# One step numbering over all query tiles, and side work cut into pieces, in an attention kernel on Trainium2

## The chip, the cores and the metric

The kernel runs on one core of a Trainium2 chip. What counts is the device time of one execution in microseconds (us), taken as the median over runs of the same compiled program. Engines are named as in the profile: PE (TensorE), DVE (VectorE), ACT (ScalarE), POOL (GpSimd) and SP (SyncE, which only issues transfers here).

## What is computed

Cut to what matters (B = 2, H = 16, DH = 64, DIM = 512, n = 2048, float32 throughout):

```python
xn = layernorm(x, g_in)
q = (xn @ Wq).reshape(b, n, H, DH).transpose(0, 2, 1, 3) * scale
k, v = split(xn @ Wkv)                      # one head of keys and values, shared by all 16
k = concat([null_k, k]); v = concat([null_v, v])
sim = einsum('bhid,bjd->bhij', q, k) + bias  # bias: (16, 2048, 2048), its own column for the null key
sim = where(causal, neg, sim); sim = where(mask, sim, neg)
out = einsum('bhij,bjd->bhid', softmax(sim), v)
return x + layernorm(out.reshape(b, n, 1024) @ Wo, g_out)
```

## The kernel before, in words

**Tiles, rows, blocks.** The 2048 queries are cut into 16 tiles t of 128. A tile has 32 rows; a *row* is one head of one batch entry, 128 queries against the (t+1) x 128 keys that the causal mask leaves. Keys go in blocks of 128, up to four blocks in a *group* (`GROUP`), so a row of tile t has G = 1 group (t < 4), 2 (t < 8), 3 (t < 12) or 4. Float32 precision is had from fp16 pairs: every operand has a high half and a low half, and a product takes three matmuls (high x high, high x low, low x high).

**A step** is one group of one row. PE does three things in it (loop `turn` of the tensor block, L753):

- `turn_p` (L687): transposes of the group that comes three steps later (`AHEAD = 3`), up to four 128x128 transposes from `ps` (the exponentials, float32 in SBUF) into a slot of the PSUM tensor `tp`, which has four slots (`TP = 4`) used in turn. Each use of a slot is a *unit* with a number; unit n waits until unit n-4 is read (`unit`, L610).
- `scores` (L672): two matmuls for a score chunk of up to 512 keys, 13 steps ahead at G = 3 and 16 at G = 4, into one of two slots of `sp`. It waits until DVE has read the chunk two before.
- `times_v` (L700): for each block three matmuls with v, 64 columns wide, into `op`. It waits for the low half of its own group.

ACT takes a transposed group out of PSUM as its high half `pth` (`p_high`, L835, the helper line L781), and takes the exponentials of a whole row (`exp`, L817, L831), with a short instruction ahead of it for tiles 8 to 15 (L828). DVE adds the bias to a score chunk and keeps the running maximum (`add_bias`, L1127, the instruction at L1152), and forms the low half `ptl` (`p_low`, L1156, the helper line L941). Each DVE instruction of L1152 but a row's first reads the maximum that the one before it wrote, and waits for it.

**Groups that the DMA turns.** In tiles 8 to 15 (`TURN_FROM = 8`) the first four blocks of each row are not transposed by PE. POOL splits them into halves `hl` (`split`, L545: a CAST, L554, and a subtraction, L555), SP issues a transposing DMA `pt<-hl` (L400), and the row's last step multiplies `pt` with v.

**Side units.** Beside a tile's steps runs work of other tiles, listed in `BESIDE`: for tile t+1 two x units (4 transposes), eight q units, one k and one v unit (12, 12 and 24 matmuls); for tile t-1 four att units (4 transposes) and four out units (24 matmuls, the product with Wo). Each one takes the next slot of the same ring `tp`, is issued by PE in one go after `times_v` of some step, is read by ACT (high half), then by DVE (low half or moments). `beside` spreads them over the tile's steps by `COST`.

**Tile ends.** Every engine runs `tile_loop` (L332) for each tile. `first` issues the tile's first three transposed groups (PE), their high halves (ACT) and low halves (DVE); the last three steps of a tile have no transposes to issue (`here`, L313). Scores do cross the end (`look_ahead`, L341). The first two rows' exponentials of a tile stand near the end of the one before (`first_exps`, `next_exps`).

```python
def first():                                # PE, once per tile
    for f in range(AHEAD):
        turn_p(t, 0, f)
        scores(t, 0, scored(t) + f)
def turn(it):                               # PE, four times per tile
    for f in range(BODY * len(groups(t))):
        if here(it, f + AHEAD, t):
            turn_p(t, it, f + AHEAD)
        ahead(f)                            # scores
        times_v(t, it, f)
        for tile, kind, i in units_beside(t, it, f):
            other(tile, kind, i)
```

Of the kernel before, what the change touches and what calls it, by code (L numbers as in the profile page):

```python
# [6 lines left out]
F32 = mybir.dt.float32  # L7
# [17 lines left out]
P = 128  # L25
DH = 64
GROUP = 4
CHUNK = GROUP * P
EXP = 2 * CHUNK
AHEAD = 3  # L30
SCORES_AHEAD = 2
TP = 4
BODY = 8
TURN_FROM = 8
HALVES = 3
# [9 lines left out]
def cond_attention(nc, x, bias, cond, mask, g_in, null_bias, wq, wkv, wo, g_out, out):  # L45
# [11 lines left out]
    with ExitStack() as ctx:  # L57
# [75 lines left out]
        sp = ctx.enter_context(nc.psum_tensor("sp", [P, 2, CHUNK], F32))  # L133
# [31 lines left out]
        unit_free = sem("unit_free")  # L165
        scores_full = sem("scores_full")
# [29 lines left out]
        def blocks(t):  # L196
            return t + 1

        def groups(t):

            return [range(g, min(g + GROUP, t + 1)) for g in range(0, t + 1, GROUP)]

        def chunk(t, ck, width=CHUNK):

            return ck * width, min((ck + 1) * width, (t + 1) * P)

# [4 lines left out]
        def exps(t):  # L211

            return 1 if turned(t) else -(-(t + 1) * P // EXP)

        def lead(t):

            return 2 if len(groups(t)) == 1 or turned(t) else 1

        def scored(t):

            G = len(groups(t))
            return 3 * G + 1 if turned(t) else min(2 * G + SCORES_AHEAD, 3 * G + 1)

        def group_here(t, at):

            return (at + 1) % len(groups(t)) if turned(t) else at
# [5 lines left out]
        def on_pe(t, at):  # L232

            return not (turned(t) and group_here(t, at) == 0)

        def bias_slots(t):
            return 4 if 4 * (t + 1) * P <= 2 * N else 2

        def edge_lead(t):

            return {1: 10, 2: 6}.get(len(groups(t)), 4)
# [5 lines left out]

# [6 lines left out]
        COST = {"x": 4, "q": 12, "k": 12, "v": 10, "att": 4, "out": 24}  # L254
# [5 lines left out]


        number = {(0, *u): n for n, u in enumerate(PROLOGUE)}
        unit_of, pe_group, pe_step, turned_row, turned_step = {}, {}, [], {}, []
        beside, group_at, exp_at, bias_at = {}, {}, {}, {}
        u, ngroup, nexp = len(PROLOGUE), 0, 0
        uses = [0] * 4
        for t in range(QT):
            G = len(groups(t))
            beside[t] = []
            group_at[t], exp_at[t], bias_at[t] = ngroup, nexp, list(uses)  # L270
# [4 lines left out]
            start_at = 0 if t + 1 < QT else 3 * BODY * G // 2  # L275
            end_at, total, before = STEPS * G - AHEAD - scored(t) - 1, sum(COST[e[1]] for e in theirs), 0
            for e in theirs:
                beside[t].append((start_at + before * (end_at - start_at) // total, e))
                before += COST[e[1]]
            for f in range(-AHEAD, STEPS * G):  # L280
                if f + AHEAD < STEPS * G:
                    if on_pe(t, (f + AHEAD) % G):
                        unit_of[t, f + AHEAD] = u
                        pe_group[t, f + AHEAD] = len(pe_step)
                        pe_step.append(ngroup + f + AHEAD)
                        u += 1
                    else:
                        turned_row[t, (f + AHEAD) // G] = len(turned_step)
                        turned_step.append(ngroup + f + AHEAD)
                for at, e in beside[t]:  # L290
                    if at == f:
                        number[e] = u
                        u += 1
            ngroup += STEPS * G
            nexp += STEPS * exps(t)
            for k in range(bias_slots(t)):
                uses[k] += H // bias_slots(t)
        for n, e in enumerate(EPILOGUE):
            number[(QT - 1, *e)] = u + n

# [946 lines left out]
```

## Time and profile before

| what | us |
|---|---|
| median of 3 runs | 2021.9 (2020.02 to 2026.28) |
| the profiled execution, own time | 2029.59 |
| its span, first to last instruction | 2027.8 |
| PE busy / DVE busy / ACT busy / POOL busy | 1769.5 / 1651.8 / 1391.6 / 891.0 |
| mean granted TensorE clock | 0.979 of full |

The profile names a group of instructions by source line, engine, operation and tiles (out<-in). Matmuls are pipelined: a record lasts longer than the distance to the next one, so the start-to-start distance is what one costs, and PE busy is not PE at its peak. A tile's stretch runs here from its first matmul into `op` to the next tile's. Tile 0 begins at 77.20 us, tile 4 at 320.90, tile 8 at 739.20, tile 12 at 1297.34 and tile 15 at 1830.7; its last product ends at 1993.8, and the last tile's att and out units follow.

### The profile page before, as it was taken

How to read it: one execution, taken by the hardware profiler on the slowest of the kernel's cores; microseconds unless marked ns; L12 is line 12 of the kernel's file. 1: busy time of each engine (PE TensorE's matmuls, PEld its weight loads, DVE VectorE, ACT ScalarE, POOL GpSimd, SP SyncE). 2: the span in 40 equal slices, each digit the busy share in tenths (PEclk: the TensorE clock that was granted, in tenths of full speed). 3: DMA queues.
4: the chain of work that ended last, by engine and by line, in shares of the span. 5: the costliest groups of instructions: out<-in, count | busy, mean ns of one | idle time of the engine just before them, and what ended most of it. 6: DMA issues, size and time to landing. Idle time of an engine off the chain costs nothing.

```text
span 2027.8 us, 60418 instructions
## 1 busy us (share of the span) xinstructions
PE 1769.5 (87%) x22976; PEld 1408.6 (69%) x22976; DVE 1651.8 (81%) x4353; ACT 1391.6 (69%) x3085; POOL 891.0 (44%) x1264
## 2 busy tenths in 40 slices
PE   0688998889999988889898989899899989999996
PEld 0567787777787866667676667677677767776775
DVE  6787888788888878878887887888888888888884
ACT  1476777676767767776776776676676677767773
POOL 4054333232313146666564654545444454445443
PEclk9899999999999999999999999999999999999998
DMA  3123233232323238668797796667568556666662
GB/s 119 34 74 87 72 98 96 68 100 81 99 86 109 71 99 185 152 154 173 150 167 149 151 158 152 143 162 135 137 131 171 140 127 162 141 155 144 160 131 48
DMA packets 324736, 251.97 MB, mean 124 GB/s; under 512 B 276193, under 2 KB 282849, under 8 KB 321378
## 3 DMA queue, kind: packets, MB, share of 16 engines
q1 hardware_dynamic: 322448, 239.39, 50.5%
q10 hardware_dynamic: 2002, 8.73, 2.5%
q8 instruction: 184, 3.01, 0.6%
q14 instruction: 102, 0.84, 0.1%
HBM read 164.18 MB, written 8.39 MB: 85 GB/s over the span
## 4 chain that ended last, share of the span: by engine, by line
PE 50%; DVE 21%; issue 14%; ACT 10%; DMA 3%; POOL 1%; DVEq 1%; ACTq 0%; POOLq 0%
PE tp L617 17%; DVE ps L1152 12%; PE tp L696 10%; PE sp L682 7%; PE sp L684 6%; ACT pth L781 4%; PE op L721 3%; PE op L725 3%; PE op L723 3%; ACT ps L831 3%; DVE ptl L941 3%; DMA pt<-hl 2%; ACT qa L781 1%; DVE qa L941 1%; PE tp L660 1%
## 5 line engine op out<-in xcount | busy, mean ns | idle before, releaser
L781 ACT ACTIVATE pth<-tp 128x512 f16<-128x512 f32 (+3 forms) x1024 | 512.5, 512 | 228.4 <-PE tp L696 224.0
L941 DVE SCALAR_TENSOR_TENSOR ptl<-tp,pth 128x512 f16<-128x512 f32 (+3 forms) x1024 | 600.6, 587 | 64.3 <-ACT pth L781 61.8
L696 PE MATMUL tp<-ident,ps 128*128 128x128 f32 x3328 | 562.8, 283 | 20.4 <-ACT ps L831 18.8
L682 PE MATMUL sp<-k,qa 128*128 128x512 f16 (+3 forms) x1280 | 451.5, 353 | 117.4 <-DVE rowmin L1152 109.8
L1152 DVE CUSTOM_DVE_ANT_0 ps<-sp,bs,rowmin 128x512 f32<-128x512 f32 (+3 forms) x768 | 494.9, 644 | 62.3 <-DVE rowmin L1152 36.3
L684 PE MATMUL sp<-k,qb 65*128 65x512 f16 (+3 forms) x1280 | 451.7, 353 | 0.0
L831 ACT ACTIVATE ps<-ps,lifted 128x1152 f32<-128x1152 f32 (+7 forms) x256 | 417.4, 1630 | 8.3
L721 PE MATMUL op<-v,pth 128*128 128x64 f16 x3328 | 401.6, 194 | 9.5 <-DVE ptl L941 9.3
L725 PE MATMUL op<-v,ptl 128*128 128x64 f16 x3328 | 399.1, 193 | 0.0
L723 PE MATMUL op<-v,pth 128*128 128x64 f16 x3328 | 398.4, 193 | 0.0
L696 PEld LDWEIGHTS tp<-ident,ps 128*128 128x128 f32 x3328 | 369.8, 143 | 36.2 <-issue 15.6
L554 POOL CAST hl<-ps 128x512 f16<-128x512 f32 x256 | 156.5, 611 | 528.6 <-ACT ps L831 511.0
L721 PEld LDWEIGHTS op<-v,pth 128*128 128x128 f16 x3328 | 313.1, 99 | 105.0 <-DVE ptl L941 12.6
L1152 DVE CUSTOM_DVE_ANT_0 ps<-sp,bs,nsn 128x512 f32<-128x512 f32 (+3 forms) x512 | 354.9, 694 | 17.9 <-PE sp L684 5.7
L723 PEld LDWEIGHTS op<-v,pth 128*128 128x128 f16 x3328 | 303.9, 98 | 94.0 <-issue 2.7
L555 POOL TENSOR_TENSOR hl<-ps,hl 128x512 f16<-128x512 f32 x256 | 296.9, 1160 | 21.1
L725 PEld LDWEIGHTS op<-v,ptl 128*128 128x128 f16 x3328 | 300.9, 98 | 0.0
L682 PEld LDWEIGHTS sp<-k,qa 128*128 128x128 f16 x1280 | 126.8, 99 | 176.6 <-DVE rowmin L1152 157.0
L831 ACT ACTIVATE ps<-ps,rowmin 128x128 f32<-128x128 f32 (+7 forms) x256 | 197.8, 773 | 6.0 <-DVE rowmin L1152 5.9
L617 PE MATMUL tp<-xth,wqh 128*128 128x256 f16 x512 | 144.1, 281 | 46.3 <-DVE wql L941 21.0
L941 DVE SCALAR_TENSOR_TENSOR qa<-tp,qa 64x256 f16<-64x256 f32 x256 | 108.3, 423 | 80.5 <-ACT qa L781 77.2
L781 ACT ACTIVATE qa<-tp 64x256 f16<-64x256 f32 x256 | 96.9, 378 | 111.8 <-PE tp L617 109.4
(129 smaller groups left out, 3194.0 us busy)
## 6 DMA issues: line engine op xcount, KB each, us to landing
bs<-in_fside_16xSxS SPq DMA_DIRECT2D x16, 1024.0 KB, 5.4
bs<-in_fside_16xSxS SPq DMA_DIRECT2D x16, 960.0 KB, 5.4
bs<-in_fside_16xSxS SPq DMA_DIRECT2D x16, 896.0 KB, 5.0
bs<-in_fside_16xSxS SPq DMA_DIRECT2D x16, 832.0 KB, 4.9
bs<-in_fside_16xSxS SPq DMA_DIRECT2D x16, 768.0 KB, 4.9
bs<-in_fside_16xSxS SPq DMA_DIRECT2D x16, 704.0 KB, 5.2
bs<-in_fside_16xSxS SPq DMA_DIRECT2D x16, 640.0 KB, 4.5
bs<-in_fside_16xSxS SPq DMA_DIRECT2D x16, 576.0 KB, 4.3
```

What stands on the lines that cost most here:

```text
L555: nc.gpsimd.tensor_tensor(low, p, high, ALU.subtract).then_inc(split_ready, 1)
L617: ins = nc.tensor.matmul(dst, a, m, start=i == 0, stop=i == len(pairs) - 1, skip_group_check=True)
L682: nc.tensor.matmul(dst, qa[:, t % 2, h, j % 2, :], k1[:, j % 2, a:e], start=True, stop=False, skip_group_check=True)
L684: nc.tensor.matmul(dst, qb[0:DH + 1, t % 2, h, j % 2, :], k2[0:DH + 1, j % 2, a:e], start=False, stop=True, skip_group_check=True).then_in ...
L696: ins = nc.tensor.transpose(tp[:, slot_of(t, it, f), i * P:(i + 1) * P], ps[:, j % ROWS, kb * P:(kb + 1) * P], ident[:, :])
L721: nc.tensor.matmul(dst, ph[:, a], v[:, kb, j % 2, 0, :], start=at == 0 and i == 0, stop=False, skip_group_check=True)
L723: nc.tensor.matmul(dst, ph[:, a], v[:, kb, j % 2, 1, :], start=False, stop=False, skip_group_check=True)
L725: ins = nc.tensor.matmul(dst, pl[:, a], v[:, kb, j % 2, 0, :], start=False, stop=last and kb == groups(t)[g][-1], skip_group_check=True)
L781: return nc.scalar.activation(dst, src, ACT.Copy, scale=scale)
L831: nc.scalar.activation(ps[:, j % ROWS, a:e], ps[:, j % ROWS, a:e], ACT.Exp, bias=most, scale=-1.0, accum_out=rsum[:, t % 2, c, j % 2, span ...
L941: return nc.vector.scalar_tensor_tensor(out=dst, in0=src, scalar=scale, in1=hi_half, op0=ALU.mult, op1=ALU.subtract)
L1152: nc.vector.tensor_tensor_reduce(ps[:, j % ROWS, a:e], sp[:, f % 2, 0:e - a], bias_row(t, j // 2, a, e), -1.0, least, ALU.add, ALU.min, ro ...
```

## The change

1. **One numbering.** `steps` lists all (row, group) pairs of all tiles. Every engine has one loop over it, and all that ran ahead within a tile now runs ahead over the tile's end. `first`, `tile_loop`, `look_ahead`, `first_exps`, `next_exps` are gone.
2. **Side units** from tile 4 on (`APART_FROM = 4`): each is cut into pieces of matmuls laid over consecutive steps, and they share one slot of `tp` of their own (slot 3) with their own semaphores; a unit's first piece waits until DVE has read the unit before it (`side_free`). The transposed groups keep the other three slots (`APART = TP - 1`). Between two units one step is left free where there is room. In tile 15 they start at row 10 (before: row 12), and in all tiles end at row 30 (before: about row 28).
3. **Low halves:** from tile 4 on DVE forms the low half of step s+2 in step s (before: s+3), after the bias addition.
4. **Exponentials:** ACT issues the exponentials of a row 5 steps (G = 3) or 6 steps (G = 4) ahead of its high halves, before 6 and 8: 1.67 and 1.5 rows instead of 2. For G = 1 and 2 the place is the same.
5. **Small:** scores one step later at G = 3; `take_o` of ACT one step later than the end of its quad of rows, never right behind it; `COST` of v 24 instead of 10.

POOL's and SP's instructions stand in the same order before and after, with waits on the same events.

```diff
+        def exp_ahead(t):
+            return {1: 2, 2: 2, 3: 5, 4: 6}[per_row(t)]
+        def scores_ahead(t):
+            return 4.0 if per_row(t) == 1 else 3.25
...
+                room = max(1, start_at + before * (end_at - start_at) // total - at - 1)
+                for k in range(room):
+                    if k * cost // room < (k + 1) * cost // room:
+                        beside[at + k].append((e, k * cost // room, (k + 1) * cost // room))
...
             def unit(n):
-                if n >= TP:
-                    eng.wait_ge(unit_free, n - TP + 1)
+                if n < apart_unit:
+                    if n >= TP:
+                        eng.wait_ge(unit_free, n - TP + 1)
+                else:
+                    eng.wait_ge(unit_free, max(n - APART, apart_unit - 1) + 1)
...
-            def other(t, kind, i):
+            def other(t, kind, i, lo, hi):
                 n = number[t, kind, i]
-                dst = tp[:, n % TP, :]
-                unit(n)
+                dst = tp[:, side_slot(t, kind, i), :]
+                if lo == 0:
+                    if (t, kind, i) not in apart:
+                        unit(n)
+                    elif n == 0:
+                        eng.wait_ge(unit_free, apart_unit)
+                    else:
+                        eng.wait_ge(side_free, n)
...
+            for step in range(BEGIN, len(steps)):
+                if step + AHEAD in pe_group:
+                    turn_p(step + AHEAD)
+                for q in pieces_at[step]:
+                    if pieces[q][0] % STEPS == 0 and pieces[q][1] == 0:
+                        queries_ready(tile_of(pieces[q][0]))
+                    scores(q)
+                if step >= 0:
+                    times_v(step)
+                for (t, kind, i), lo, hi in beside[step]:
+                    other(t, kind, i, lo, hi)
...
+                while next_row < ROWS_ALL and first_step[next_row] <= ahead:
+                    exp(next_row)
+                    next_row += 1
...
+                while next_low < len(steps) and next_low <= step + (
+                        AHEAD if tile_of(row) < APART_FROM else LOW_AHEAD):
+                    if on_pe(next_low):
+                        p_low(next_low)
+                    next_low += 1
```

**The order at three places.** First, PE at the end of tile 11 and the start of tile 12 (`tp<-ident,ps` are transposes, `sp<-k,qa` and `sp<-k,qb` scores, `op<-v` products). Before, behind the last product of tile 11:

```order
L725 MATMUL op<-v,pt 128x64
L696 MATMUL tp<-ident,ps 128x128 x4
L682 MATMUL sp<-k,qa 128x512
L684 MATMUL sp<-k,qb 128x512
L696 MATMUL tp<-ident,ps 128x128 x4
L682 MATMUL sp<-k,qa 128x512
L684 MATMUL sp<-k,qb 128x512
L696 MATMUL tp<-ident,ps 128x128
L682 MATMUL sp<-k,qa 128x128
L684 MATMUL sp<-k,qb 128x128
L682 MATMUL sp<-k,qa 128x512
L684 MATMUL sp<-k,qb 128x512
```

Now, around the third group of tile 12's first row:

```order
L753 MATMUL op<-v,ptl 128x64
L725 MATMUL tp<-ident,ps 128x128
L713 MATMUL sp<-k,qa 128x128
L715 MATMUL sp<-k,qb 128x128
L749 MATMUL op<-v,pt 128x64
```

Before, three groups are transposed behind one another with no product between them, and tile 12's first product comes behind them. Now the third of these groups (one block wide) stands ahead of the last step of tile 11, the products `op<-v,pt`.

Second, PE at a q unit of tile 13 that runs in tile 12. Before, where the unit begins:

```order
L725 MATMUL op<-v,ptl 128x64
L617 MATMUL tp<-xth,wqh 128x256
L617 MATMUL tp<-xtl,wqh 128x256
L617 MATMUL tp<-xth,wql 128x256
L617 MATMUL tp<-xth,wqh 128x256
L617 MATMUL tp<-xtl,wqh 128x256
```

Now, one of its pieces:

```order
L753 MATMUL op<-v,ptl 128x64
L637 MATMUL tp<-xth,wqh 128x256
L637 MATMUL tp<-xtl,wqh 128x256
L637 MATMUL tp<-xth,wql 128x256
L725 MATMUL tp<-ident,ps 128x128 x4
L713 MATMUL sp<-k,qa 128x512
```

Before, twelve of the L617 rows stand in one run; now three, and the next transposes follow.

Third, ACT in tile 12 (`pth` are high halves of groups, `lifted` and `ps` belong to the exponentials, `xth` and `qa` are side units). Before:

```order
L781 ACTIVATE pth<-tp 128x512
L828 ACTIVATE lifted<-rowmin,powers 128x1
L831 ACTIVATE ps,rsum<-ps,lifted 128x1664
L781 ACTIVATE pth<-tp 128x512
L781 ACTIVATE pth<-tp 128x128
```

Now:

```order
L793 ACTIVATE pth<-tp 128x512 x2
L793 ACTIVATE pth<-tp 128x128
L836 ACTIVATE lifted<-rowmin,powers 128x1
L839 ACTIVATE ps,rsum<-ps,lifted 128x1664
L793 ACTIVATE qa<-tp 64x256 x2
```

The exponentials stood behind the first of a row's three high halves; now they stand behind the third, where the next step is one that the DMA has turned and that needs no high half.

## Rows read from the trace of the kernel before

**Rows 1.** The page: busy time of each engine, and the longest chain by engine

```profile
PE 1769.5 (87%) x22976; PEld 1408.6 (69%) x22976; DVE 1651.8 (81%) x4353; ACT 1391.6 (69%) x3085; POOL 891.0 (44%) x1264
...
PE 50%; DVE 21%; issue 14%; ACT 10%; DMA 3%; POOL 1%; DVEq 1%; ACTq 0%; POOLq 0%
```

**Rows 2.** Windows: tiles 0-3, 4-7, 8-11, 12-14, 15; then tile 12

```profile
core 0: us, PE busy (x) PEld busy (x) DVE busy (x) ACT busy (x) POOL busy (x), PEclk, DMA share, GB/s
77.20:320.90 243.70, 213.20 (x2445) 177.53 (x2443) 197.03 (x562) 176.44 (x567) 95.96 (x179) 0.96 0.28 78
320.90:739.20 418.30, 380.73 (x4859) 314.60 (x4857) 354.49 (x949) 303.05 (x710) 112.09 (x194) 1.00 0.29 88
739.20:1297.30 558.10, 496.45 (x6647) 388.72 (x6646) 450.19 (x1206) 394.37 (x833) 328.82 (x434) 0.98 0.77 158
1297.30:1830.70 533.40, 483.93 (x6522) 378.25 (x6521) 445.55 (x1178) 374.15 (x720) 245.53 (x322) 0.99 0.64 144
1830.70:1993.80 163.10, 156.34 (x2243) 119.41 (x2241) 142.70 (x337) 121.53 (x206) 76.62 (x99) 1.00 0.65 140
1297.30:1470.10 172.80, 151.49 (x2046) 118.12 (x2045) 141.11 (x394) 117.72 (x240) 82.05 (x108) 0.99 0.65 143
```

**Rows 3.** Windows: four rows at tile 11's end, nine in tile 6, eleven in 15

```profile
1283.00:1305.66 22.66, 18.34 (x231) 14.01 (x229) 17.75 (x49) 14.02 (x28) 12.04 (x17) 0.92 0.58 134
523.85:553.93 30.08, 29.24 (x375) 24.44 (x373) 27.04 (x70) 23.89 (x56) 4.98 (x10) 1.00 0.40 130
1835.75:1889.97 54.22, 53.26 (x749) 38.73 (x748) 50.89 (x123) 43.07 (x71) 30.85 (x40) 1.00 0.81 177
```

**Rows 4.** DVE's groups of instructions in tiles 8 to 15 (739.2 to 1993.8)

```profile
L1152 DVE CUSTOM_DVE_ANT_0 ps<-sp,bs,rowmin 128x512 f32<-128x512 f32 (+3 forms) x632 | 421.0, 666 | 59.8 <-DVE rowmin L1152 35.7 <-PE sp L684 20.3 <-issue 0.5
L941 DVE SCALAR_TENSOR_TENSOR ptl<-tp,pth 128x512 f16<-128x512 f32 (+3 forms) x638 | 387.4, 607 | 53.6 <-ACT pth L781 51.4
...
L941 DVE SCALAR_TENSOR_TENSOR qa<-tp,qa 64x256 f16<-64x256 f32 x112 | 47.4, 423 | 43.3 <-ACT qa L781 41.9
...
L1116 DVE BATCH_NORM_STATS2 yhalf<-tp 128x6 f32<-128x256 f32 x32 | 13.8, 432 | 44.4 <-ACT y L781 44.4
```

**Rows 5.** Timeline of PE inside tile 12: start, duration, instruction, idle before it

```profile
1361.39 0.19 PE L721 MATMUL op<-v,pth 128*128 128x64 f16 x1
...
1361.74 0.63 PE L696 MATMUL tp<-ident,ps 128*128 128x128 f32 x4
1362.21 0.38 PE L682 MATMUL sp<-k,qa 128*128 128x512 f16 x1
...
1362.64 0.19 PE L721 MATMUL op<-v,pth 128*128 128x64 f16 x1
...
1364.06 0.39 PE L682 MATMUL sp<-k,qa 128*128 128x512 f16 x1 [0.55 <-DVE rowmin L1152]
```

**Rows 6.** Timeline of DVE at the end of tile 11

```profile
1292.88 0.69 DVE L941 SCALAR_TENSOR_TENSOR ptl<-tp,pth 128x512 f16<-128x512 f32 x1 [0.55 <-ACT pth L781]
...
1295.36 0.69 DVE L941 SCALAR_TENSOR_TENSOR ptl<-tp,pth 128x512 f16<-128x512 f32 x1 [1.11 <-ACT pth L781]
...
1299.75 0.69 DVE L941 SCALAR_TENSOR_TENSOR xtl<-tp,xth 128x512 f16<-128x512 f32 x1 [0.88 <-ACT xth L781]
```

**Rows 7.** The longest chain: one out unit, 24 matmuls in a run

```profile
1896.67 2.78 PE tp L617 x24
```

**Rows 8.** The page: ACT's and DVE's half of a q unit, two of each per unit

```profile
L941 DVE SCALAR_TENSOR_TENSOR qa<-tp,qa 64x256 f16<-64x256 f32 x256 | 108.3, 423 | 80.5 <-ACT qa L781 77.2
L781 ACT ACTIVATE qa<-tp 64x256 f16<-64x256 f32 x256 | 96.9, 378 | 111.8 <-PE tp L617 109.4
```

**Rows 9.** The transposing DMA (L400): time from issue to landing

```profile
DMA to landing us min/median/max: 3.0/4.3/17.8
```

**Rows 10.** Waits of the whole trace: in total, times, longest

```profile
POOL hl L554 <- DMA pt<-hl: 16.7, 4, 9.1
...
PE op L721 <- DMA pt<-hl: 10.8, 2, 6.6
```

More of the change, by code:

```diff
@@ new lines, in cond_attention @@
+        BEGIN = -AHEAD - 1
+        pieces_at = {step: [] for step in range(BEGIN, len(steps))}
+        piece = 0
+        for step in range(BEGIN, len(steps)):
+            row, at = steps[min(max(step + AHEAD, 0), len(steps) - 1)]
+            done = row + (at + 1) / per_row(tile_of(row)) if step > BEGIN else 0
+            while piece < len(pieces):
+                theirs = pieces[piece][0]
+                part = (pieces[piece][1] // CHUNK + 1) / len(row_adds[theirs])
+                if theirs >= int(done) + ROWS or theirs + part > done + scores_ahead(tile_of(row)):
+                    break
+                pieces_at[step].append(piece)
+                piece += 1
@@ L251, in cond_attention @@
+        assert piece == len(pieces)
         BESIDE = [("x", 0), ("x", 1)] + [("q", i) for i in range(8)] + [
@@ L262, in cond_attention @@
         number = {(0, *u): n for n, u in enumerate(PROLOGUE)}
[L263 to L266, printed above, removed]
+        apart = set()
+        unit_of, beside = {}, {step: [] for step in range(BEGIN, len(steps))}
+        units, sides = len(PROLOGUE), 0
         for t in range(QT):
-            G = len(groups(t))
-            beside[t] = []
-            group_at[t], exp_at[t], bias_at[t] = ngroup, nexp, list(uses)
             theirs = ([(t + 1, *e) for e in PROLOGUE] if t + 1 < QT else []) + (
@@ L280, in cond_attention @@
[L280 to L293, printed above, removed]
@@ new lines, in cond_attention @@
+                for k in range(room):
+                    if k * cost // room < (k + 1) * cost // room:
+                        beside[at + k].append((e, k * cost // room, (k + 1) * cost // room))
+        for step in range(-AHEAD, len(steps)):
+            if step + AHEAD in pe_group:
+                if step + AHEAD >= first_step[STEPS * APART_FROM] and APART_FROM not in unit_of:
+                    unit_of[APART_FROM] = units
+                unit_of["p", step + AHEAD] = units
+                units += 1
+            for e, lo, hi in beside[step]:
+                if e not in apart:
+                    number[e] = units
+                    units += 1
@@ L1215, in _ @@
-                tile_loop(eng, t, first, turn)
+                    if t == 0 and r < 2 * BODY and r % 2 == 1:
+                        if r < BODY:
+                            wo_maxes(r // 2)
+                        else:
+                            wo_low(r % BODY // 2)
+                for e, lo, hi in beside[step]:
+                    if hi == COST[e[1]]:
+                        other(*e)
             norm_y(QT - 2)
```

553 lines of the change are left out of this document (258 added, 295 removed).

## The prediction

> **What bounds the kernel now.** I read the page first [rows 1]. No engine is full: PE is busy for 87% of the span, DVE for 81%, ACT for 69%, and the longest chain changes hands all the time (PE 50%, DVE 21%, ACT 10%, 14% issue). That is the picture of a pipeline whose stages wait for each other in turn, not of one that a single engine bounds. Then I cut the span by tiles [rows 2]. DVE's share is 81% in tiles 0-3, 85% in 4-7, 81% in 8-11, 84% in 12-14 and 87% in tile 15.
>
> PE's real load needs the distance from start to start, since its records overlap. Inside a step of tile 12 [rows 5] four transposes take 0.47 us (1361.74 to 1362.21), a pair of score matmuls 0.43 (1362.21 to 1362.64) and twelve products 0.35 (1361.39 to 1361.74). A matmul of a side unit takes 0.11 (24 in 2.78, [rows 7]). A row of tile 12 has 13 blocks: three full score chunks and a short one (1.40 us), 39 products (1.13) and nine transposes (about 1.1), 3.6 in all; the side units bring 204 matmuls of 0.11 and some short ones per tile, about 26 us or 0.8 us per row. That makes 4.4 us per row. The tile's 32 rows took 172.8 us, 5.40 per row [rows 2], and DVE's 141.1 us of work are again 4.4 per row. So two engines each have about 82% of a row's time to do, and both wait.
>
> Where they wait is the next view, DVE's groups in tiles 8 to 15 [rows 4]. Over 1254.6 us of span it has 1038.4 us of work [rows 2] and 216 us of idle time: 35.7 behind its own running maximum (nothing in the change touches that), 51.4 behind ACT's high halves, 20.3 behind scores, and 41.9 + 44.4 = 86.3 behind ACT's reading of q and out units, which itself waits for PE to finish 12 or 24 matmuls in one go. PE mirrors it: 0.55 us idle behind DVE at 1364.06 [rows 5].
>
> Two stretches show how dense it can get [rows 3]. Nine rows inside tile 6, seven of them with a q unit: PE 29.24 of 30.08 us, DVE 27.04, which is 90%. Eleven rows of tile 15 without side units: DVE 50.89 of 54.22, 94%. A tile's end shows the opposite: four rows around the end of tile 11 take 22.66 us with DVE at 78%, and the granted clock averages 0.92 of full, so a part of them ran at 1.2 GHz instead of 2.4.
>
> **The change part by part.**
>
> *One numbering.* At a tile's end the transposes stop three steps early, and three groups are then transposed with no product between. DVE waits 0.55, 1.11 and 0.88 us there [rows 6] with the first x unit in the way. Its four rows took 22.66 us [rows 3]. Four at tile 12's mean of 5.40 are 21.6, and three of them belong to tile 11 with 12 blocks for 13, which makes 20.3; at the density that I come to below, 90%, it is 4.9 per row of tile 12 and 18.4 for the four. So an end costs 2.4 to 4.3 us too many, and 15 ends 35 to 65 us. The bias transfer of tile 8 will still be late, since its two wide slots are free only when tile 7 is through; I leave that end as it is.
>
> *Side units in pieces.* The number of matmuls stays. What goes is DVE's 86 us behind them [rows 4], but not all: DVE still waits for ACT's half of each unit.
>
> *Low halves a step later, exponentials half a row later.* The order on ACT puts 2 us of exponentials where no high half is due. This is aimed at the 51.4 us behind ACT. No instruction is added, and PE asks for the low half only at its own product, one step later than DVE now makes it.
>
> *Small parts.* Scores later by a step at G = 3, `take_o` later, another `COST` for v: nothing, covered by scores that are still over three rows ahead. If that cover went, it would show as DVE behind scores, 20.3 us now [rows 4]. POOL and SP keep their order; nothing is moved past their queues.
>
> These parts share the same idle time, so adding them would count it twice. I take the sum by density instead. In tiles 8 to 15 DVE at the 90% of the tile 6 stretch gives 1038.4 / 0.90 = 1154 us, against 1254.6: **-101**. Why 90 and not 94: the 94% stretch has no side units, and PE's own load in tiles 12 to 15 is nearly as large as DVE's. In tiles 4 to 7, 354.5 / 0.90 = 394 against 418.3: **-24**. In tiles 0 to 3 units stay whole, and only three ends go, at 4 us each, the upper part of that: **-12**. The ends are contained in the first two numbers. Sum -137: 2027.8 becomes about 1891 us of span, 1892.6 with the 1.8 us around it (2029.59 for the profiled execution). That execution was 7.7 us slower than the median of the runs, so the forecast is **1885 us**.
>
> Bounds. The small end: only the ends go, and at the least that they cost, -35, 2021.9 - 35 = 1987; something given back takes it to 2000. The large end: tiles 8 to 15 at 94% (1105, -150), tiles 4 to 7 at 94% too (377, -41), ends of tiles 0 to 3 at 4.3 us (-13), 1818. I take the middle by the stretch that has side units in it.
>
> A rule that speaks against the change: the Trainium skill's "Perfetto Trace Analysis", section "Matmuls", says that independent matmul groups should rotate through different PSUM banks, so that their evacuation overlaps the next group's matmuls. Here all side units now share one bank, and groups have three instead of four. If the rule decides, it is the second rival below. Another rule, in "Trainium Kernel Development and Optimization", section "Performance Expectations", takes PE's distance from its peak from the busy share of LDWEIGHTS and not from matmuls; here that is 69% [rows 1], where my distances give 82% for tile 12. By the rule PE would not be a limit at all, which is the third rival's case.
>
> **The rivals.**
>
> 1. *Only the ends.* The engines stay coupled: DVE must wait for ACT's high half of a side unit either way, so pieces give nothing and only tile ends shrink, 35 to 65 us. Against it: 86 us of DVE's idle time follow on runs of matmuls. It gives 1957 to 1987, 1972 us in the middle.
> 2. *The single side slot, slower.* Before, a side unit waited for a slot used four units earlier; now its first piece waits until DVE has read the unit just before. From PE's last matmul that takes 2 x 378 ns on ACT and 2 x 423 ns on DVE for a q unit [rows 8], 1.6 us, plus whatever stands ahead in both queues (0.69 us for a low half [rows 6], 0.67 for a bias chunk [rows 4]). The free step between two units gives two steps of 1.25 us [rows 5] plus pieces, about 3 us. If queues make the release later than that, PE stands still with transposes and scores behind the waiting matmul, and ACT and DVE starve. It decides from 137 / 228 = 0.60 us on average over the 228 units of tiles 4 to 15 (20 in each but the last, 8 there): beyond that the gain is gone. At 0.8 us each it is +182 - 137 = +45, 2067 us. For it: x and att units lie one step apart, with no step between. Against: they are 6 of 20.
> 3. *Better than forecast.* DVE alone bounds tiles 8 to 15 at 94%: 1105 us instead of 1154, 49 less, 1836; with the other tiles below 1825.
> 4. *No change.* The groups that the DMA turns become the wait. Exponentials come half a row (2.7 us) later; split and transfer follow (4.3 us in the median, up to 17.8 [rows 9]). PE waited for them only twice, 10.8 us in all, POOL 16.7 in four waits [rows 10]. It takes ten times as many long landings to eat 100 us; then the time is 2000 to 2028.
>
> **How the numbers follow.** Forecast with its own spread, 1825 to 1940: 0.64. Only ends or little more, 1940 to 2000: 0.16. Below 1825: 0.03. Rival 4: 0.02 for 2000 to 2016 and 0.05 within 0.3%. Slower by the side slot: 0.10. A measurement of this kernel can tell 0.3%, 6 us, from no change. The range 1825 to 2000 leaves out 0.03 + 0.02 + 0.05 + 0.10 = 0.20. Faster: 0.64 + 0.16 + 0.03 + 0.02 = 0.85; same 0.05; slower 0.10.
>
> **What would show it.** In the profile after: each tile's windows with DVE at 88 to 92%; at the end of tile 11 no idle time over 0.5 us on DVE, and a granted clock of 1.00 there; in DVE's groups of tiles 8 to 15 idle time of out moments and q halves at a third of 86 us, and that behind `pth` below 15 us. Wrong by rival 2: side matmuls (L637 then) with much idle time before them, ended by DVE's side instructions. Wrong by rival 4: `op<-pt` behind the DMA by tens of us. Wrong by rival 1: DVE near 84% inside tiles, with clean ends.

## The result and the profile after

The changed kernel takes 2009.7 us in the median of 5 runs (2006.1 to 2014.1), the one before 2021.9: a ratio of 0.9937, with a 95% interval of 0.9912 to 0.9963. It is faster, by 12 us, where 137 were forecast. The profiled execution has a span of 2012.2 us, 15.6 less than the one of before.

First the windows of the changed kernel, for tiles 0-3, 4-7, 8-11, 12-14, 15 and what follows tile 15. They answer to [rows 2].

```profile
core 0: us, PE busy (x) PEld busy (x) DVE busy (x) ACT busy (x) POOL busy (x), PEclk, DMA share, GB/s
77.20:315.60 238.40, 206.84 (x2445) 175.78 (x2443) 196.93 (x564) 174.73 (x566) 95.37 (x178) 0.97 0.29 81
315.60:747.30 431.70, 390.10 (x4857) 315.64 (x4854) 362.25 (x946) 304.78 (x707) 109.33 (x191) 0.98 0.28 85
747.30:1301.80 554.50, 495.29 (x6649) 385.11 (x6648) 451.00 (x1205) 398.21 (x834) 330.24 (x437) 0.97 0.73 159
1301.80:1809.70 507.90, 478.73 (x6521) 363.02 (x6520) 443.82 (x1180) 384.44 (x721) 244.76 (x322) 1.00 0.61 151
1809.70:1969.70 160.00, 153.63 (x2242) 118.89 (x2242) 144.28 (x338) 124.84 (x212) 78.15 (x102) 0.99 0.63 145
1969.70:2012.20 42.50, 21.00 (x112) 14.13 (x112) 9.76 (x19) 4.36 (x10) 9.47 (x11) 0.70 0.11 37
```

The 15.6 us of the two profiled spans are a balance. Against [rows 2] tiles 0-3 became 5.3 us shorter, 8-11 3.6, 12-14 25.5 and 15 3.1. Tiles 4-7 became 13.4 us *longer*, and the stretch behind tile 15 grew from 34.0 (2027.8 less 1993.8) to 42.5. DVE's work is what it was within about 1%, except in tiles 4-7 (362.25 for 354.49 us). Its share is 81% in tiles 8-11, as before, and 87% in 12-14, where it was 84%; 84% in tiles 4-7 is no more than the 85% before.

Next DVE's groups in tiles 8 to 15 of the changed kernel (747.3 to 1969.7), against [rows 4].

```profile
L1141 DVE CUSTOM_DVE_ANT_0 ps<-sp,bs,rowmin 128x512 f32<-128x512 f32 (+3 forms) x633 | 421.5, 666 | 91.9 <-PE sp L715 70.2 <-DVE rowmin L1141 17.3 <-issue 0.6
L928 DVE SCALAR_TENSOR_TENSOR ptl<-tp,pth 128x512 f16<-128x512 f32 (+3 forms) x639 | 386.1, 605 | 3.6 <-ACT pth L793 3.3
L1141 DVE CUSTOM_DVE_ANT_0 ps<-sp,bs,nsn 128x512 f32<-128x512 f32 x252 | 187.4, 744 | 27.5 <-issue 23.2 <-PE sp L715 2.4
...
L928 DVE SCALAR_TENSOR_TENSOR qa<-tp,qa 64x256 f16<-64x256 f32 x112 | 47.4, 423 | 29.3 <-ACT qa L793 27.8
...
L1103 DVE BATCH_NORM_STATS2 yhalf<-tp 128x6 f32<-128x256 f32 x32 | 13.7, 427 | 9.5 <-ACT y L793 9.4
```

The waits that the change was aimed at did go: behind ACT's high halves 51.4 us became 3.3, behind q and out units 86.3 became 37.2. But scores, which cost DVE 20.3 us, now cost it 70.2, and a row's first bias addition (`nsn`) has 27.5 us of idle time before it, where it had 1.8; for most of it the profile names no releaser. Both groups of bias additions together wait 119.4 us instead of 61.6. DVE waits as before, for another reason: PE comes late. In tiles 8-15 it was idle for 216 us of 1254.6 and is now idle for 183 of 1222.4. So the next view is PE's groups in tiles 4 to 15 of the changed kernel (315.6 to 1969.7).

```profile
L637 PE MATMUL tp<-woh,ath 128*128 128x256 f16 x384 | 105.8, 276 | 23.1 <-DVE atl L928 22.6 <-DVE yhalf L1103 0.2
...
L637 PE MATMUL tp<-xth,wqh 128*128 128x256 f16 x352 | 98.4, 279 | 21.8 <-DVE qa L928 17.3 <-DVE xtl L928 4.0
L691 PE MATMUL tp<-ident,att 128*128 128x128 f32 x192 | 31.4, 284 | 5.8 <-DVE qa L928 3.6 <-DVE yhalf L1103 0.8 <-DVE k L928 0.8
...
L656 PE MATMUL tp<-ident,xin 128*128 128x128 f32 x88 | 15.0, 295 | 24.6 <-DVE xtl L928 24.6
```

PE stands 75 us before these four kinds of side units (with the k and v units, 86). Before an x unit, and behind `qa`, it waits for the single slot, until DVE has read the unit before. Behind `atl` it is often the slot and the operand at once: an out unit multiplies att's low half. Such operand waits were there before the change, 12.1 us behind `xtl` and 8.9 behind `atl` in tiles 4 to 15. What had been far larger was another wait: before, PE stood 101.3 us in front of scores, now it stands 24.1. So the waits in front of side units mostly take the place of others; in all, PE was idle for 156 us of tiles 4 to 15 and is idle for 136. While PE stands, the transposes and scores queued behind the waiting matmul don't go out either. The worst place is the first row of each tile. Here is PE's timeline at the start of tile 6 of the changed kernel, and below it DVE's.

```profile
518.39 0.66 PE L656 MATMUL tp<-ident,xin 128*128 128x128 f32 x4 [2.79 <-DVE xtl L928]
518.88 0.60 PE L725 MATMUL tp<-ident,ps 128*128 128x128 f32 x4
...
521.03 0.42 PE L637 MATMUL tp<-xth,wql 128*128 128x256 f16 x1
521.25 0.42 PE L637 MATMUL tp<-xth,wqh 128*128 128x256 f16 x1
```

```profile
516.31 1.42 DVE L1053 TENSOR_SCALAR y<-y,yst 128x512 f32<-128x512 f32 x2
517.65 0.68 DVE L928 SCALAR_TENSOR_TENSOR xtl<-tp,xth 128x512 f16<-128x512 f32 x1
519.71 0.69 DVE L928 SCALAR_TENSOR_TENSOR xtl<-tp,xth 128x512 f16<-128x512 f32 x1 [1.38 <-ACT xth L793]
```

The two x units fall into the same step here (4 of 252 matmuls' room in 60 steps is less than one step). The second waits 2.79 us for the first to leave the single slot, with both `norm_y` instructions (`y<-y,yst`) ahead of that low half in DVE's queue. Then DVE runs dry for 1.38 us. The four transposes right behind the wait still come at full speed, 0.49 us to the next group (518.39 to 518.88). The side matmuls from 521.03 to 521.25 are 0.22 us apart, twice the usual 0.11: from 519.4 to 522.7 the granted clock is 0.50, which is 1.2 GHz. Windows of the changed kernel, for three rows inside tile 12, then for the first rows of tiles 6 and 12:

```profile
1432.92:1447.09 14.17, 14.17 (x194) 10.59 (x194) 11.90 (x35) 9.36 (x19) 6.96 (x10) 1.00 0.42 105
514.61:522.98 8.37, 5.58 (x48) 4.17 (x47) 5.64 (x13) 4.19 (x12) 6.47 (x8) 0.80 0.17 53
1301.81:1309.38 7.57, 5.36 (x67) 3.93 (x67) 6.86 (x16) 5.20 (x12) 1.81 (x2) 1.00 0.65 175
```

The first row of tile 6 takes 8.37 us with a granted clock of 0.80, where the next takes 2.83 with as many q matmuls (but without the two x units). Before the change that first row took 6.1. At tile 12 the drained end of [rows 3] did go away: the last row of tile 11 and the first of tile 12 took 8.35 and 8.32 us before and take 3.01 and 7.57 now, at a clock of 1.00, with a longest idle time of 0.71 us on DVE in that first row.

In the three rows inside tile 12 PE's records leave no gap at all in 14.17 us, 4.72 a row. That doesn't mean that PE never waits there, since a record lasts longer than the distance to the next one and covers a short wait. The timeline of the weight loads (PEld) shows it, here with PE's of the same moment:

```profile
1437.31 0.38 PE L715 MATMUL sp<-k,qb 65*128 65x512 f16 x1
1437.68 0.20 PE L749 MATMUL op<-v,pth 128*128 128x64 f16 x1
```

```profile
1437.68 0.10 PEld L749 LDWEIGHTS op<-v,pth 128*128 128x128 f16 x1 [0.49 <-DVE ptl L928]
```

From this score matmul to the product behind it there are 0.37 us, where there are usually 0.22. At six places in the three rows a distance is longer than usual in this way, by 0.75 us in all. Without that a row takes 4.47 us.

The stretch behind tile 15, on PE's timeline of the changed kernel:

```profile
1975.45 1.11 PE L691 MATMUL tp<-ident,att 128*128 128x128 f32 x4 [1.41 <-DVE atl L928]
...
1984.29 0.66 PE L691 MATMUL tp<-ident,att 128*128 128x128 f32 x4 [0.94 <-DVE yhalf L1103]
```

The last tile's att and out units share the one slot too, so each waits for the one before with nothing else to do. `whole_units`, `numbering_only` and `whole_spaced` below keep this: only tiles are free of the slot there, not the end.

### The profile page after: what moved, and what is told of

Its sections match the earlier page's. It is cut to its first block, busy times and chain, and to the rows that moved or that the text cites. A ratio compares the mean times of both kernels' runs of the same rounds, so it can differ in the third digit from the quotient of the medians.

```text
span 2012.2 us, 60418 instructions
## 1 busy us (share of the span) xinstructions
PE 1767.5 (88%) x22976; PEld 1389.3 (69%) x22976; DVE 1660.1 (83%) x4353; ACT 1408.9 (70%) x3085; POOL 890.3 (44%) x1264
## 3 DMA queue, kind: packets, MB, share of 16 engines
q8 instruction: 184, 3.01, 0.6%
## 4 chain that ended last, share of the span: by engine, by line
PE 57%; DVE 18%; issue 8%; ACT 8%; DMA 3%; POOL 0%; DVEq 0%; SPq 0%; POOLq 0%; ACTq 0%
PE tp L637 15%; PE tp L725 13%; PE sp L713 8%; PE sp L715 8%; DVE ps L1141 7%; PE op L749 4%; PE op L753 4%; PE op L751 4%; DVE ptl L928 4%; ACT ps L839 3%; DMA pt<-hl 2%; ACT pth L793 2%; DVE qa L928 2%; DVE atl L928 1%; ACT qa L793 1%
## 5 line engine op out<-in xcount | busy, mean ns | idle before, releaser
L793 ACT ACTIVATE pth<-tp 128x512 f16<-128x512 f32 (+3 forms) x1024 | 524.9, 515 | 354.7 <-PE tp L725 347.8
L725 PE MATMUL tp<-ident,ps 128*128 128x128 f32 x3328 | 552.7, 280 | 23.1 <-DVE ptl L928 16.5
L749 PEld LDWEIGHTS op<-v,pth 128*128 128x128 f16 x3328 | 311.3, 99 | 153.7 <-DVE ptl L928 70.2
L725 PEld LDWEIGHTS tp<-ident,ps 128*128 128x128 f32 x3328 | 384.7, 143 | 44.2 <-DVE ptl L928 29.7
L637 PE MATMUL tp<-woh,ath 128*128 128x256 f16 x512 | 143.8, 281 | 32.7 <-DVE atl L928 31.3
```

The costliest lines, as they stand in the source:

```text
L637: ins = nc.tensor.matmul(dst, a, m, start=i == 0, stop=i == len(pairs) - 1, skip_group_check=True)
L725: ins = nc.tensor.transpose(tp[:, unit_slot(n), i * P:(i + 1) * P], ps[:, row % ROWS, kb * P:(kb + 1) * P], ident[:, :])
L749: nc.tensor.matmul(dst, ph[:, a], v[:, kb, b, 0, :], start=at == 0 and i == 0, stop=False, skip_group_check=True)
L793: return nc.scalar.activation(dst, src, ACT.Copy, scale=scale)
```

## The experiments

Every kernel was timed beside the kernel before on the same chip, 5 rounds each. "Change" means the changed kernel. The table gives medians, ratios to the kernel before with their intervals, and the lengths of the stretches in the profiled execution. The kernel before had medians of 2021.9, 2025.8, 2030.0 and 2026.8 us in the four batches, so kernels are compared by their ratios: "worth 20 us" below means a difference of 0.01 in the ratio, times 2021.9, and "in tiles 4 to 7" a difference between two profiled executions.

| kernel | us | ratio, 95% | tiles 4-7 | 8-11 | 12-14 | 15 | after |
|---|---|---|---|---|---|---|---|
| before | 2021.9 | 1 | 418.3 | 558.1 | 533.4 | 163.1 | 34.0 |
| change | 2009.7 | 0.9937 (0.9912-0.9963) | 431.7 | 554.5 | 507.9 | 160.0 | 42.5 |
| whole_units | 2003.2 | 0.9884 (0.9848-0.9919) | 409.6 | 571.1 | 507.5 | 158.1 | 41.7 |
| spaced | 1965.4 | 0.9696 (0.9664-0.9727) | 413.1 | 522.8 | 504.8 | 159.6 | 42.3 |
| exps_back | 2017.9 | 0.9951 (0.9926-0.9976) | 429.5 | 544.4 | 521.7 | 154.4 | 40.0 |
| low_three | 1985.5 | 0.9799 (0.9761-0.9837) | 411.5 | 550.0 | 505.5 | 159.2 | 39.7 |
| spaced_low_three | 1938.5 | 0.9557 (0.9527-0.9588) | 393.4 | 518.8 | 504.6 | 159.0 | 40.5 |
| numbering_only | 2006.2 | 0.9892 (0.9861-0.9924) | 411.0 | 545.8 | 522.5 | 163.1 | 40.1 |
| norm_and_last | 1994.6 | 0.9833 (0.9805-0.9862) | 421.5 | 553.7 | 505.0 | 158.8 | 35.7 |
| combined | 1927.0 | 0.9505 (0.9476-0.9535) | 394.6 | 511.1 | 501.9 | 159.0 | 36.3 |
| combined_norm | 1917.8 | 0.9458 (0.9435-0.9482) | 390.7 | 511.4 | 500.7 | 158.9 | 34.7 |
| combined_one_piece | 1975.8 | 0.9742 (0.9718-0.9766) | 403.8 | 545.5 | 506.5 | 158.3 | 35.1 |
| whole_spaced | 1963.7 | 0.9677 (0.9651-0.9703) | 401.8 | 533.2 | 508.2 | 159.5 | 42.8 |
| spaced_x | 1994.0 | 0.9831 (0.9808-0.9854) | 421.7 | 543.4 | 507.8 | 158.8 | 39.9 |

**Whole units** undo the cutting, the slot (but for the units behind tile 15) and the low halves' place; one numbering and later exponentials stay.

```diff
-APART_FROM = 4
+APART_FROM = 16
...
-        apart_unit = unit_of[APART_FROM]
+        apart_unit = unit_of.get(APART_FROM, units)
```

> One numbering and the later exponentials alone: side units stay whole and in the ring of four slots in all tiles, and low halves are formed three steps ahead. Theory A (the single side slot gives back what the rest earns): tiles 4 to 7 lose their 13 us, the end after tile 15 its 8.5 us, each tile's first row its wait of 2 to 3 us, while the clean tile ends stay; 1980 to 1995 us. Theory B (cutting the units is what earns in tiles 12 to 15, and the slot costs little): tiles 12 to 15 go back to what they took before; 2010 to 2025 us.

Neither theory held alone. Tiles 4 to 7 are 22 us shorter than in the change, as theory A said. The total, 1.2% under the kernel before, lies between the two. Tiles 12 to 14 stayed at 507.5, so cutting units is not what earned there, against theory B. Tiles 8-11 stand at 571 mostly because PE waits for groups that the DMA turns, 29.8 us there, the longest 9.0 in tile 8 and 8.1 in tile 11; in the change it is 9.3, in `numbering_only` 6.5. This is the wait that rival 4 names. Why it is that long in this kernel alone is not shown. And in the ring of four a tile's first row is no better. PE's timeline at the start of tile 8 of this kernel:

```profile
727.50 0.63 PE L656 MATMUL tp<-ident,xin 128*128 128x128 f32 x4
728.61 0.63 PE L656 MATMUL tp<-ident,xin 128*128 128x128 f32 x4
733.33 0.27 PE L637 MATMUL tp<-xth,wqh 128*128 128x256 f16 x1 [3.63 <-DVE xtl L928]
```

The x units don't wait for each other here, but the first q unit waits 3.63 us for their low halves. So the slot alone is not the cause; how closely the units stand has a part in it.

**Spaced.** More room for the short units in the change:

```diff
+        SPACE = dict(COST, x=12, att=12)
...
-            total, before = sum(COST[e[1]] for e in theirs), 0
+            total, before = sum((COST if t < APART_FROM else SPACE)[e[1]] for e in theirs), 0
...
-                before += cost
+                before += (COST if t < APART_FROM else SPACE)[e[1]]
```

> The change with one thing different: x and att units (4 transposes) get the room of 12 matmuls, so that no unit's first piece stands less than two steps behind the end of the unit before it. Theory A: PE's waits before the second x unit and before what follows an att unit (25 and 23 us in tiles 4 to 15) mostly go, with the starved stretch behind each; 20 to 40 us less than the change, 1970 to 1990 us. Theory B: within 5 us of the change, 2005 to 2015 us.

A ratio of 0.9696 against the change's 0.9937: the spacing is worth 49 us, a little beyond theory A's figure. In the profiled executions 32 us of it lie in tiles 8 to 11 and 19 in tiles 4 to 7. PE's waits before the four kinds of side units fall from 75 to 38 us, those before the x units from 24.6 to 3.9. The four rows around each of the 15 tile ends took 242.9 us together in the change and take 202.2 here, in part because q units now lie behind these rows.

**Exponentials back** and **low halves three steps ahead**, each by itself:

```diff
-            return {1: 2, 2: 2, 3: 5, 4: 6}[per_row(t)]
+            return {1: 2, 2: 2, 3: 6, 4: 8}[per_row(t)]
```

> The change with the exponentials of tiles 8 to 15 two rows ahead again (6 and 8 steps). Theory A does not need them later: within 5 us of the change. If their place is what took away DVE's 51 us behind ACT's high halves, about half of those come back: 2025 to 2040 us, with DVE's idle time before ptl over 20 us.

```diff
-LOW_AHEAD = 2
+LOW_AHEAD = 3
```

> The change with low halves three steps ahead of the products again in tiles 4 to 15. If the later low half is what took away the 51 us behind ACT: 10 to 30 us slower than the change, most of it in tiles 4 to 11. If the exponentials' place did it: within 5 us. It could also be faster in tiles 4 to 7, where PE's transposes wait 14.7 us for low halves in the ring of three: 5 us less.

The exponentials' place is worth 14 us in tiles 12 to 14 (507.9 against 521.7) and *costs* 10 in tiles 8 to 11 and 6 in tile 15; its total, 0.9951 against 0.9937, is not told apart from nothing. DVE's idle time behind ACT's high halves in tiles 8 to 15 did not come back either: 3.4 us, where over 20 were expected if the exponentials' place had removed it. The expectation of 10 to 30 us more without the later low half missed in sign. That edit was a loss: without it the kernel is 28 us faster (0.9799 against 0.9937), 20 of them in tiles 4 to 7, and the idle time behind the high halves stays at 3.6 us. PE's transposes in tiles 4 to 7, first in the change, then in this run:

```profile
L725 PE MATMUL tp<-ident,ps 128*128 128x128 f32 x832 | 140.0, 282 | 15.6 <-DVE ptl L928 14.7
```

```profile
L725 PE MATMUL tp<-ident,ps 128*128 128x128 f32 x831 | 136.5, 278 | 1.8 <-ACT ps L839 1.3
```

With three slots the transposes for step s+3 reuse the slot of step s, so they wait for the low half of s, which DVE now forms one step later. The wait before the transposes accounts for 14 of the 20 us there. In tiles 8 to 15 DVE's idle time before bias additions falls from 119.4 to 106.6 us. In a ring of four the later low half was not tried: there DVE would free slots in another order than PE takes them, and the count they share would let PE write too early.

**Do they add?**

> The change with both edits that gained: room of 12 matmuls for x and att units, and low halves three steps ahead. If they remove two different waits of PE (the side slot's, and the transposes' for a slot in the ring of three), they add: -44 and -24 us from the change's 2010 make 1940 to 1950 us. If both fill the same idle time: 1960 to 1966 us, no better than the spacing alone.

They add. The two ratios alone predict 0.9937 - 0.0241 - 0.0138 = 0.9558; measured was 0.9557, or 1938.5 us.

**Numbering only** is `whole_units` with the exponentials two rows ahead.

> One numbering alone: whole side units in the ring of four, low halves three steps ahead, exponentials two rows ahead as before the change. If clean tile ends are worth what I took (35 to 65 us): 1957 to 1987 us. The tiles' first rows, where PE still waits for the two x units, speak for less: 2000 to 2015 us. Against the run with whole units (exponentials later, 2003 us) tiles 12 to 14 should be slower by 10 to 15 us and tiles 8 to 11 not.

2006 us, the smaller of the two expected gains. One numbering, with the few small parts that come with it, is worth about 1% (22 us), not the 35 to 65 us that clean ends were to bring. The stretch behind tile 15 is 6 us longer in it, since it keeps the single slot there. Counted at the ends alone the forecast nearly came true: the four rows around each of the 15 ends took 269.4 us before and take 235.8 here, 34 less. Against `whole_units` tiles 12 to 14 are 15 us longer, as expected, and DVE's idle time behind ACT's high halves in tiles 8 to 15 is 41.7 us against 3.3.

**Norm and last.** In the change `norm_y` goes from row 0 to row 2 of a tile, and the units behind tile 15 take the ring's slots in turn:

```diff
-        for e in EPILOGUE:
-            apart.add((QT - 1, *e))
-            number[(QT - 1, *e)] = sides
-            sides += 1
-        assert all(number[e] < apart_unit for e in number if e not in apart)
+        for n, e in enumerate(EPILOGUE):
+            number[(QT - 1, *e)] = units + n
...
-                    if r == 0 and t > 1:
+                    if r == 2 and t > 1:
                         norm_y(t - 2)
```

> The change with two edits at separate places: DVE's two norm_y instructions of a tile's start come two rows later, so that they don't stand before the low half of the first x unit; and the att and out units behind tile 15 take the ring of three in turn and not the side slot. Starts: PE's wait in the first row was 2.2 to 3.0 us with 1.5 us of norm_y in it; 1 to 2 us off each of 12 tiles. End: 42.5 us becomes about 34. Together 2010 - 8 - 18 = 1984, from 1980 to 1995 us. If DVE's norm_y only hides behind other waits: 2002 us.

0.9833 against 0.9937, worth 21 us. By the profiled executions the end gives 7 us as expected, tiles 4 to 7 give 10 and 12 to 14 give 3. Tiles 8 to 11 give 1, so I expected too much there; the total stands at the upper edge of the 1980 to 1995 us.

**The combination** of both places for short units and low halves, the end in the ring, and exponentials at 6 steps for G = 3 and for G = 4, then with `norm_y` later, then with each unit in one piece:

```diff
-                    if k * cost // room < (k + 1) * cost // room:
-                        beside[at + k].append((e, k * cost // room, (k + 1) * cost // room))
+                    if k == 0:
+                        beside[at + k].append((e, 0, cost))
```

> Room of 12 for x and att units, low halves three steps ahead, exponentials 2 rows ahead at G = 3 and 1.5 at G = 4 (each where its run was faster), and the units behind tile 15 in the ring. If the parts add: 1945 from the first two, -8 for the end, -5 to -10 for tiles 8 to 11: 1927 to 1935 us. If only the side slot matters: about 1957 us.

> The combination (1927 us) with norm_y two rows later. In the run with norm_y and the end together the tiles gained about 8 us beside the end, all in tiles 4 to 7 and in spots; with the x units spaced the norm has less to stand in front of: 1920 to 1927 us. If the spacing already takes all: 1927 +- 3.

> The combination with every side unit issued in one piece, at the step of its first piece, in the slot of its own. What the pieces are worth by themselves: if DVE's idle time behind runs of 12 and 24 matmuls was the cost that I took it for (86 us in tiles 8 to 15), 40 to 80 us slower, 1965 to 2005 us. If PE's load bounds and a late piece is only work at another time: within 10 us of 1927.

The combination runs at 1927 us, as the sum of its parts, and with `norm_y` later at 1918, 5.4% under the kernel before: the lowest median here, though the two intervals just overlap. Cutting the units is worth 48 us once they are well placed (0.9742 against 0.9505), 34 of them in tiles 8 to 11 and 9 in tiles 4 to 7. In tiles 12 to 15 it is worth 4. The wait that the cutting was aimed at shows it: DVE's idle time behind ACT's q and out units in tiles 8 to 15 is 29.8 us in the combination and 97.6 with units in one piece. Two windows, tiles 4-7 and 8-11 of the combination, show what density came out:

```profile
317.90:712.50 394.60, 375.28 (x4856) 311.84 (x4855) 356.58 (x945) 302.42 (x706) 109.11 (x191) 1.00 0.30 92
712.50:1223.60 511.10, 480.82 (x6649) 379.46 (x6648) 449.74 (x1205) 394.71 (x835) 331.30 (x437) 1.00 0.81 172
```

DVE is busy for 90% and 88%. And PE's waits before side units in tiles 4 to 15 of the combination, against those of the change above:

```profile
L635 PE MATMUL tp<-woh,ath 128*128 128x256 f16 x384 | 104.8, 273 | 10.1 <-DVE atl L926 9.5 <-DVE nsn L1092 0.4
L635 PE MATMUL tp<-xth,wqh 128*128 128x256 f16 x352 | 96.6, 274 | 18.2 <-DVE qa L926 14.1 <-DVE xtl L926 3.5
L689 PE MATMUL tp<-ident,att 128*128 128x128 f32 x192 | 43.8, 295 | 3.9 <-DVE qa L926 1.3 <-DVE yhalf L1101 1.1 <-DVE k L926 1.0
L654 PE MATMUL tp<-ident,xin 128*128 128x128 f32 x88 | 19.5, 294 | 4.4 <-DVE xtl L926 4.3
```

37 us instead of 75 (40 instead of 86 with k and v), most of the difference before the x units (24.6 to 4.4) and before the out units (23.1 to 10.1).

**Whole units, spaced**, and **x units alone spaced** (`SPACE = dict(COST, x=12)` in the change):

> Whole units in the ring of four (2003 us), with the room of 12 for x and att units. If spacing helps only because of the side slot's round trip: within 5 us of 2003. If bunched units cost something in themselves (the first q unit waits for the low half of the second x unit, the out units for those of att): 1980 to 1990 us.

> The change with more room for the x units alone. PE waited 25 us before the second x unit and 23 us before what follows an att unit in tiles 4 to 15. If both count by their waits: half of the spacing's 44 us, 1985 to 1990 us. If the first row (8.3 us in tile 6 for 2.8) is the larger part: 1970 to 1980 us.

Spacing in the ring of four, with whole units, gains 42 us by itself (0.9677 against 0.9884), more than I gave it in either case. So the bunching cost much without the single slot too. But 38 of the 42 lie in tiles 8 to 11 of the profiled executions, where PE's waits for the DMA's groups fall from 29.8 to 2.3 us at once. Whether the spacing did that is not shown, and how much of the 42 is bunching stays open. The x units alone bring 0.9831 against 0.9937, 21 us, a little under half the spacing's 49; the rest is the att units' or needs both.

One-piece units in the single slot (`combined_one_piece`, 0.9742) are 13 us *slower* than whole units in the ring of four (0.9677), although they have the better end. Nearly all of it lies in tiles 8 to 11 (545.5 against 533.2). It is not shown to be the price of waiting for the slot: PE waits only 7.0 us before its side units there, 4.8 in the ring. The transposed groups have three slots for four in that kernel, and its exponentials stand 6 steps ahead at G = 3 for 5. Pieces in the single slot, spaced and with low halves three steps ahead (`spaced_low_three`, 0.9557), are 24 us *faster* than that ring of four. Pieces in the ring of four were not tried, so it is not known whether the pieces need the slot.

## Why the prediction was wrong

**What bounds the kernel.** Right: no engine is full, and the time lies in mutual waits. PE's load of 4.4 us for a row of tile 12 was right too: three rows of the change give 4.47 once their short hidden waits are taken off. Tile 12 would take some 141 to 143 us by that, an estimate, and it reached 162.0 in the combination. So more of the idle time is left there than PE's busy share lets one think.

**The sum by density.** This is the step that failed: I applied the 90% of the tile 6 stretch to all tiles and put the waits that the change itself brings at nothing. In tiles 8 to 15 that gave -101 us and measured was -32 (1222.4 for 1254.6). In tiles 4 to 7 it gave -24 and measured was +13, in tiles 0 to 3 -12 and -5, and the end behind tile 15, which the sum did not have, brought +8.5. DVE reached 81 to 87% in tiles 8 to 14 and 84% in tiles 4 to 7; only tile 15 has its 90%. What stood in the way was the bunching of short units in front of one slot (49 us by the ratios), the low half one step later in a ring of three (28 us) and the slot at the end (7 us); the combination without them is at 1927 us. The density itself was attainable or nearly so: the corrected order has 394.6 us in tiles 4 to 7 (394 forecast) and 511.1 + 501.9 + 159.0 = 1172 in tiles 8 to 15 (1154 forecast).

**"Side units in pieces."** The expected effect on DVE took place, 86.3 to 37.2 us against the third (29) that was named as the sign. Waits came back under another name, 20.3 to 70.2 behind scores. Two causes show in the runs, by DVE's idle time before all bias additions in tiles 8 to 15: 61.6 us before, 119.4 in the change, 95.2 with the units spaced, 106.6 with the low half back at three steps, and 74.2 with both. I had the slot as rival 2, with x and att units as the evidence for it, but only as a case that ends slower. The prediction has these units one step apart; in tiles 4 to 7 the two x units even share a step. The rival's limit, 0.60 us on average over 228 units, was not reached: 86 us are 0.38 each, operand waits included. So it counted, through placement, but did not decide alone. Its rule stands in the Trainium skill's "Perfetto Trace Analysis", section "Matmuls" (independent groups should rotate through PSUM banks). The runs agree with it in sign where whole units are compared, 13 us, with the reservation above on what that difference is made of. Yet the fastest version keeps the one slot, for its pieces.

**"PE asks for the low half only at its own product."** False, and it cost 28 us, 20 of them in tiles 4 to 7. In a ring of three the transposes ask for it as well, and come first. Of two edits each looks harmless alone; the fourth slot taken away and the low half made later meet in one wait. That 51.4 us behind ACT would fall was right (3.3), but the later low half was not needed for it: with three steps it is 3.6 us. With whole units the exponentials' place alone does it (41.7 in `numbering_only`, 3.3 in `whole_units`), and in the change that place is not needed either (3.4 in `exps_back`). Those 38 us brought nothing in the total (0.9892 and 0.9884): tiles 12 to 14 became 15 us shorter and tiles 8 to 11, where PE then waited for the DMA's groups, 25 longer.

**"One numbering."** Mechanism right, size near the low end: 35 to 65 us forecast, 34 measured in the four rows around each end, 22 in the total (0.9892), with 6 of the difference behind tile 15. What is left at a tile's start is the chain of two x units and the first q unit with ACT, `norm_y` and low halves between them, 3.63 us of wait in the ring of four.

**"Exponentials half a row later."** Worth 14 us at G = 4, minus 10 at G = 3. No single place fits both. In tiles 12 to 14 ACT waits 94 us for transposes in the change and 132 with the exponentials back; in tiles 8 to 11 POOL waits 185 us for exponentials in the change and 145 with them back. Those are large differences, but which wait turns the balance is not settled by these runs.

**The end behind tile 15** was missing from the sum: 8.5 us, 7 of them from the same slot (`norm_and_last`), at the one place where nothing can hide it.

**Rivals and chances.** The time fell into rival 4's band of 2000 to 2016 us, which had a chance of 0.02, but not by its cause: PE waited 9.3 us for the DMA's groups in tiles 4 to 15, not more than before. Among the versions measured, rival 4's wait shows only in `whole_units`. The range ended at 2000 because I took the clean ends as a gain of which little could be given back. The same diff holds edits worth 5% where they are well placed, and a placement that cost nearly as much.

## What to carry to other kernels

A slot or semaphore given to one kind of work makes its units a chain of their own. Compare their spacing in the queue with the full round trip through all readers, and begin with the short units and the places where several stand together. When a buffer ring gets shorter and a consumer later in the same change, write down for each producer which release it now waits for. A busy share of 100% doesn't show that PE never waits; look at the distances between starts and at the weight loads. Take a density from another stretch only as what the order could reach, and add the waits that the new order brings.

## What the runs showed of the hardware

Side matmuls can stand between transposes, scores and products without a gap in PE's records: three rows of tile 12 ran so at a granted clock of 1.00. In these rows the weight loads are busy for 10.59 of 14.17 us, 75%. In the tile 6 stretch of [rows 3], with PE busy for 29.24 of 30.08 us, they are at 24.44, 81%. The Trainium skill ("Trainium Kernel Development and Optimization", section "Performance Expectations") takes the LDWEIGHTS share, beside MFU (the share of the peak rate of arithmetic), as the measure. By these rows it stays well under 100% in this kernel even where PE is nearly full, so the 69% over the span did not mean 31% of room.

One wait of 2.8 us was followed by a fall of the granted clock to 0.50: the transposes right behind it stood 0.12 us apart, the side matmuls 2.2 us later 0.21, in a row that averages 0.80. In the first row of tile 12, with 2.2 us of idle time in all, it stayed at 1.00.

The transposing DMAs landed at different speeds although the transfers are the same. Time from issue to landing in tiles 12 to 14, first in the change, then in `exps_back`:

```profile
DMA to landing us min/median/max: 3.0/3.1/8.9
```

```profile
DMA to landing us min/median/max: 3.0/4.9/9.4
```

With the exponentials two rows ahead (8 steps at G = 4) the median is 4.9 us, and 5.4 in `numbering_only` and in the kernel before; with them 6 steps ahead it is 3.1, in `whole_units`, `spaced` and the combination as well. So in tiles 12 to 14 it goes with the place of the exponentials and not with the side units. What a transfer meets at the one time and not at the other is not settled.
